# A scan that starts from the constant 1, with the carried state multiplied into its first factor on ScalarE

## The edit

In the second and fourth chunk ScalarE waits for its own exp, and then multiplies the first column of the tile's factors in PSUM by the carried state, in place. It signals a new semaphore `ca`, for which the scan waits instead of `exp`. The scan has 1.0 as its initial value there: its first step is then (a\*h)\*1 + w. The first and third chunk are as before.

```diff
@@ a_exp
         a.activation(out=sl(pa, (J % 2) * TN, TN), in_=sl(dtr, (dd % 3) * TN, TN),
                      func=AF.Exp, scale=col(C_A + ti)).then_inc(s["exp"], 1)
+        c = J // NJ
+        if c % 2:
+            first = sl(pa, (J % 2) * TN, 1)
+            a.wait_ge(s["exp"], J + 1)
+            a.activation(out=first, in_=first, func=AF.Identity,
+                         scale=sl(cy, J % NJ, 1)).then_inc(s["ca"], 1)
@@ v_scan
-        v.wait_ge(s["exp"], J + 1)
+        if c % 2:
+            v.wait_ge(s["ca"], (c // 2) * NJ + j + 1)
+        else:
+            v.wait_ge(s["exp"], J + 1)
...
-            initial=sl(cy, j, 1) if c % 2 else 0.0,
+            initial=1.0 if c % 2 else 0.0,
```

## What the kernel has to compute

```python
def step(h, inp):
    dt_t, b_t, c_t, u_t = inp
    a_bar = jnp.exp(dt_t[..., None] * A[None, :, None, :])
    h = a_bar * h + (dt_t * u_t)[..., None] * b_t[:, :, None, :]
    y_t = jnp.einsum('bhds,bhs->bhd', h, c_t)
    return (h, y_t)
```

## Baseline

| what | value |
|---|---|
| median of 3 runs | 5224.22 us |
| the profiled execution | 5228.2 us |
| its span, slowest core | 5226.4 us |
| VectorE, ScalarE, GpSimd, TensorE busy | 93%, 54%, 63%, 60% |
| scan with initial value 0.0: 768, mean | 2267 ns, idle before all of them 6.6 us |
| scan with initial value from `cy`: 768, mean | 2329 ns, idle before all of them 3.9 us |
| copy of the last column (128x1) on ScalarE: 768, mean | 187 ns |
| `hb L1821` (the scans) in the chain that ended last | 40% of the span |

### Its profile

One profiled execution on the slowest core, in us unless ns is written; L12 is line 12 of the kernel. 1 busy time (PEld: TensorE's weight loads), 2 busy tenths in 40 slices (PEclk: granted clock), 3 DMA queues, 4 the chain that ended last, 5 costly groups with the idle time before them and its releaser, 6 DMA issues.

```text
span 5226.4 us, 51942 instructions; the slowest of 8 cores (5213.0 to 5226.4 us)
## 1 busy us (share of the span) xinstructions
PE 3110.1 (60%) x10800; PEld 1169.2 (22%) x10800; DVE 4854.3 (93%) x2946; ACT 2796.6 (54%) x4248; POOL 3305.2 (63%) x1600
## 2 busy tenths in 40 slices
PE   4933564743573665756636556666575575675579
PEld 2301121210121222222212112222122222221224
DVE  4189999999999999999999999999999999999954
ACT  4636667745766654444467676544444444444431
POOL 1057767777767766676677676766666667667720
PEclk9955685955595887878857768797787787786789
DMA  9533564622342343443424435344344344343414
GB/s 148 145 109 87 91 147 90 134 75 67 66 133 74 92 138 107 119 117 100 110 79 85 117 79 148 100 112 129 99 109 118 104 121 112 103 113 110 121 54 145
DMA packets 252739, 562.74 MB, mean 108 GB/s; under 512 B 26384, under 2 KB 76432, under 8 KB 251600
## 3 DMA queue, kind: packets, MB, share of 16 engines
q1 hardware_dynamic: 250768, 539.50, 39.9%
q0 software_dynamic: 1664, 19.93, 2.8%
HBM read 495.62 MB, written 103.56 MB: 115 GB/s over the span
## 4 chain that ended last, share of the span: by engine, by line
DVE 51%; issue 23%; ACT 10%; PE 9%; DMA 4%; DVEq 1%; POOL 1%; SPq 1%; ACTq 0%; POOLq 0%
DVE hb L1821 40%; DVE wb L1803 7%; ACT pa L1482 5%; PE pg L844 2%; ACT cy L1487 1%; PE pa L1015 1%; PE py L1022 1%; PE pg L870 1%; PE pg L920 1%; DMA dur<-g_du 1%; DVE ba L1679 1%; POOL mb L1895 1%; PE pg L891 1%; DMA fa<-g_xn 1%; PE pg L857 1%
## 5 line engine op out<-in xcount | busy, mean ns | idle before, releaser
L1895 POOL TENSOR_TENSOR mb<-hb,bcl 128x1024 bf16<-128x1024 f32 x1536 | 3264.0, 2126 | 1692.7 <-DVE wb L1803 1477.7
L1482 ACT ACTIVATE pa<-dtr,cols 128x1024 f32<-128x1024 f32 x1536 | 1713.8, 1116 | 2004.3 <-DVE hb L1821 1996.7
L1065 PE MATMUL py<-mb,sel 128*128 128x512 bf16 x3072 | 1150.7, 481 | 1442.8 <-POOL mb L1895 1358.7
L1821 DVE TENSOR_TENSOR_SCAN hb<-pa,cy,wb 128x1024 f32<-128x1024 f32 x768 | 1759.7, 2329 | 3.9 <-ACT pa L1482 3.9
L1821 DVE TENSOR_TENSOR_SCAN hb<-pa,wb 128x1024 f32<-128x1024 f32 x768 | 1705.8, 2267 | 6.6 <-ACT cy L1487 4.7
L1803 DVE TENSOR_TENSOR wb<-dur,bcl 128x3072 bf16<-128x3072 bf16 x512 | 928.1, 1813 | 23.2 <-DMA dur<-g_du 23.2
L1065 PEld LDWEIGHTS py<-mb,sel 128*128 128x128 bf16 x3072 | 263.7, 103 | 2247.8 <-issue 2103.6
L920 PE MATMUL pg<-ba,wst 128*128 128x512 bf16 x1536 | 449.4, 451 | 258.7 <-DVE fa L1672 182.3
L870 PE MATMUL pg<-ba,wst 128*128 128x512 bf16 x1280 | 321.2, 399 | 118.4 <-ACT fa L1346 102.6
L920 PEld LDWEIGHTS pg<-ba,wst 128*128 128x128 bf16 x1536 | 162.7, 111 | 538.4 <-issue 433.7
L844 PE MATMUL pg<-fa,kdb 128*128 128x512 f32 x448 | 223.5, 646 | 54.5 <-ACT kdb L1276 54.5
(11 more groups left out here) (179 smaller groups left out, 2603.7 us busy)
## 6 DMA issues: line engine op xcount, KB each, us to landing
dtr<-g_dt SPq DMA_DIRECT2D x256, 512.0 KB
dur<-g_du SPq DMA_DIRECT2D x256, 256.0 KB
wst<-g_gu SPq DMA_DIRECT2D x112, 512.0 KB, 4.2
wst<-g_dn SPq DMA_DIRECT2D x56, 512.0 KB, 8.6
wst<-g_bcw SPq DMA_DIRECT2D x96, 256.0 KB, 4.6
fa<-x SPq DMA_DIRECT2D x32, 512.0 KB, 5.0
g_xn<-fa SPq DMA_DIRECT2D x32, 512.0 KB, 4.7
wst<-g_pw SPq DMA_DIRECT2D x64, 256.0 KB, 5.7
```

The source lines that it names most:

```text
L1065: i = t.matmul(out=sl(py, hf * 512, 512), lhsT=sl(sel, d8 * 128, 128), rhs=sl(mb, (J % 4) * TN + hf * 512, 512), start=first, stop=last, s ...
L1482: a.activation(out=sl(pa, (J % 2) * TN, TN), in_=sl(dtr, (dd % 3) * TN, TN), func=AF.Exp, scale=col(C_A + ti)).then_inc(s["exp"], 1)
L1821: v.tensor_tensor_scan(out=sl(hb, (J % 3) * TN, TN), data0=sl(pa, (J % 2) * TN, TN), data1=sl(wb, (g % 2) * 3072 + (j % 3) * TN, TN), init ...
L1895: g.tensor_tensor(out=sl(mb, (J % 4) * TN, TN), in0=sl(hb, (J % 3) * TN, TN), in1=sl(bcl, ((c % 2) * 12 + 6 + ti) * TN, TN), op=ALU.mult). ...
```

## Forecast, written ahead of the run

Between head and tail VectorE was taken to bound the kernel, the scans alone being 40% of the chain of waits. 5224 us less 46 for the scans plus 12 for stalls gave 5190 us, range 5176 to 5220 us.

## Timing with the edit

The edit hardly moved the run time (-0.45%).

| | before | after |
|---|---|---|
| median, each over 19 runs | 5230.55 us | 5214.75 us |
| lowest | 5222.36 us | 5193.79 us |
| ratio, with its 95% interval | | 0.9955 (0.9934 to 0.9976) |
| the profiled execution | 5228.2 us | 5227.36 us |

The kernel is faster by 0.45%, somewhere between 0.24% and 0.66%. The median of such executions was 5224.4 us before (12 of the 25 later ones taken beside the first four experiments) and 5195.8 us after (9 of 19), a difference of 28.6 us.

What follows compares the result with a forecast made beforehand.

Steps and rivals of the forecast that it cites:

- The likeliest case: Whole kernel: 5190 us, within the 0.89 chance given to a change within 1%.
- 46 us off the scans: VectorE, 768 scans: a constant initial value saves 0.06 us each, about 46 us, all on the path.
- The constant 1 costs what the constant 0 does: VectorE scans: initial value 1 should take as long as the constant 0; no separate time given.
- The multiplication is hidden behind an ordinary tile: ScalarE, plain tiles: factors ready 0.4 us later, hidden in the 1.4 us average wait for VectorE after each exp.
- Identity came among exps without a table load: ScalarE: Identity needs no table load, since L1399 is one among exps with no load; no time added.
- 12 us of stalls: ScalarE, background work between two exps: stalls of 0.2 to 0.3 us at 40 to 50 places, nearly all second chunk.
- The way to a slower kernel: Second chunk: background work leaves ScalarE 0.4 us late at 250 of 384 tiles, costing 100 us, 5278 us; slower chance 0.06.

Runs made afterwards that it cites:

- the first four experiments: Ratios to before: constant 1 without multiplication 0.9973; multiplication with initial value from memory 0.9997; GpSimd products 128 columns shorter in before 0.9932, in after 0.9863.

## Looking back

### Why the prediction was right, and where a step of it was not

The prediction was 5190 us, 34 us (0.65%) less than before, with a range of 5176 to 5220 us and 0.89 on a change within 1%. The measured median is 5214.75 us, the ratio 0.9955, and the executions in which all eight cores had a mean granted clock over 0.752 have a median of 5195.8 us, 28.6 us less than before. Direction and range held. The likeliest case was 25 us below the median of all runs and 6 us below that of these executions.

**The main cause.** The kernel is faster because a scan with a constant as its initial value holds VectorE 0.06 us less than one that reads it from memory, and VectorE is the bound in the two chunks (the second and fourth) where that is changed. With the constant alone, the carried state left out and nothing added on ScalarE, those chunks were 35.9 us shorter together, more than with the full change (29.5 us). With a column of zeros from memory as the initial value of the scans of the other two chunks, a scan there went from 2267 to 2331 ns and the kernel to 1.0052 of its time.

**46 us off the scans: right.** 768 scans at 0.06 us. The scans' busy time fell by 47.2 us. From the start of each to the start of the next instruction, with the waits of VectorE set apart, they gave 45.0 us.

**The constant 1 costs what the constant 0 does: right.** All 1536 scans have a mean of 2267 ns.

**The multiplication is hidden behind an ordinary tile: right.** It takes 0.24 us (0.29 us were forecast) and starts 0.10 us after its exp, on average. Identity came among exps without a table load, as foreseen: ScalarE had 14 loads on core 7 before and after.

**12 us of stalls, at 40 to 50 places where background work stands between two exps, nearly all in the second chunk: this step failed.** ScalarE's share is some 5 to 6 us: the multiplication alone, with the initial value still read from memory, made the two chunks 5.2 us longer, and taking it out of the full change made them 6.4 us shorter. It is spread over both chunks, 2.6 and 2.7 us. The scans that come too early for their factors are not there: on core 7 they waited for a multiplication twice, 0.23 us in the second chunk and 5.40 us in the fourth. At that second tile the scan had waited 3.88 us before, too, while ScalarE waited for TensorE. More than half of ScalarE's share is a few waits of VectorE's background work for ScalarE's tanh: 9.5 us before, 12.7 us after.

**The term that was missing is GpSimd.** It took back more than ScalarE, about 10 us. GpSimd multiplies each scan's result by C in 2.13 us, a length that the change doesn't touch. When the scans get shorter, its product of the second of three scans runs 0.23 us instead of 0.17 us into `wb`, VectorE's product for the next three scans, and `wb` goes from 1.78 to 1.84 us: 0.06 us back for three scans that gave 0.18 us. In the two chunks, from start to next start, `wb` took back 7.1 us and VectorE's background instructions 3.5 us. With GpSimd's products an eighth shorter in both kernels (the last 128 of 1024 columns left out) both disappear (-0.7 and +0.6 us), and the same change takes 39.6 us off the two chunks and not 29.5 us.

The Trainium skill says in SBUF — State Buffer, section Who interferes with whom, that a VectorE instruction with two SBUF inputs contends with a GpSimd instruction that reads SBUF, and one with at most one SBUF input (outside the two-port modes) does not. The trace agrees in the main: over the whole kernel `wb` and the background instruction L1701, whose inputs are both in SBUF, grew by 12 and 42 ns, while L1679, with one input in SBUF and one in PSUM, took 658 ns before and after. L1672, also with one input in each, grew by 7 ns, and no run here shows why. The Trainium skill also says in SBUF — State Buffer, section SBUF: two separate sides, that of such a pair the one that starts first holds the shared ports for its whole length, and the other is blocked. `wb` grew by 0.06 us when the overlap grew from 0.17 to 0.23 us, and where a product of GpSimd ran 0.69 us into it, it took 2.32 us, 0.48 us more for 0.46 us more of overlap. The first part of the overlap is free, though: with 0.17 us of it `wb` took 1.78 us, against some 1.75 us without any, so that by an estimate from these rows about 0.14 us cost nothing.

**The sum.** By the traces of core 7 the scans gave 45.0 us, waits, nearly all for ScalarE, took back 5.1 us and longer instructions beside GpSimd 10.5 us, which leaves 29.4 us; the executions with all eight cores over 0.752 show 28.6 us. That the forecast came as near as 6 us is in part luck: ScalarE was put 6 to 7 us too dear and GpSimd's 10 us were left out, and these two misses partly cancelled.

**The way to a slower kernel did not come.** It had ScalarE late by 0.4 us at 250 tiles of the second chunk, for 100 us. On core 7 one scan of that chunk waited for a multiplication, for 0.23 us.

### What to carry to other kernels

Price an operand, not only an instruction: a scalar taken from memory instead of a constant cost 0.06 us in each of 768 instructions of the engine that bounds, and moving its use to an engine with idle time behind it paid although that engine got 181 us more work. When an instruction of the bounding engine becomes shorter, look at which neighbours on a shared path keep their length: the gain moves them against each other, and the instructions beside the changed one pay. And read joined rows of a timeline with care, since dividing three instructions by a length that isn't theirs invented a rule that a single row refutes.

### What the runs showed of the hardware that was not expected

- A VectorE scan of 128x1024 takes 2264 ns (median) with a constant initial value and 2334 ns with one in SBUF; from start to next start it is 2.20 against 2.26 us where the scan stands alone. From start to next start a column of zeros and a carried state cost the same.
- `wb` behind three scans takes 1.78 us when GpSimd's product ends 0.17 us into it, 1.84 us when it ends 0.23 us into it, 2.32 us when it ends 0.69 us into it, and mostly 1.73 to 1.76 us where GpSimd's products are an eighth shorter.
- A ScalarE multiplication of 128x1 in PSUM with its factor in SBUF takes 236 ns, a copy of 128x1 from SBUF to SBUF 187 ns, and an instruction that waits for its predecessor on ScalarE starts 0.10 us after it.
